# A fused two-layer graph network on one core: the second layer's bias written into PSUM by ScalarE, and block numbers read later on VectorE

**Trace summary.** One profiled execution on the slowest core, in us unless ns is written; L12 is line 12 of the kernel. 1 busy time (PEld: TensorE's weight loads), 2 busy tenths in 40 slices (PEclk: granted clock), 3 DMA queues, 4 the chain that ended last, 5 costly groups with the idle time before them and its releaser, 6 DMA issues. The chain is left out here.

```text
span 14433.6 us, 337836 instructions
## 1 busy us (share of the span) xinstructions
PE 10095.4 (70%) x82777; PEld 8680.3 (60%) x83480; DVE 9611.0 (67%) x39568; ACT 4328.9 (30%) x8019; POOL 6260.4 (43%) x6544
## 2 busy tenths in 40 slices
PE   2511555555555553999999999688888888887884
PEld 1311444444444442888888888577777766666663
DVE  7998666666666663555555555455599975559998
ACT  1300333333333331555555555544400002220000
POOL 0211777777777775222222222000067740007774
PEclk9755666666666666999999999899999999999997
DMA  4340333333333332333333333266667777763335
GB/s 143 100 145 14 61 61 61 61 61 61 61 61 61 61 61 38 104 105 105 104 105 105 105 105 104 84 193 191 191 197 205 204 143 91 91 91 99 103 103 89
DMA packets 1900253, 1490.55 MB, mean 103 GB/s; under 512 B 593919, under 2 KB 1704191, under 8 KB 1900023
## 3 DMA queue, kind: packets, MB, share of 16 engines
q1 hardware_dynamic: 1530231, 768.12, 21.3%
q0 software_dynamic: 313472, 683.21, 20.6%
q10 hardware_dynamic: 56448, 37.89, 0.8%
HBM read 866.89 MB, written 621.66 MB: 103 GB/s over the span
## 5 line engine op out<-in xcount | busy, mean ns | idle before, releaser
L719 POOL DMA_INDIRECT rec<-edge_dr,ixr x3328 | 3157.9, 949 | 1322.1 <-issue 882.3
L1100 POOL DMA_INDIRECT big_a<-row_dr,wix x960 | 907.6, 945 | 2465.9 <-PE ps_e L1223 1886.8
L823 PE MATMUL ps<-ident_b,hot_d 128*128 128x128 bf16 x3328 | 449.5, 279 | 2075.6 <-DVE dup L769 2071.3
L798 ACT ACTIVATE turned<-ps 128x1024 bf16<-128x1024 bf16 x832 | 851.2, 1023 | 2970.0 <-PE ps L825 2836.0
L1567 POOL DMA_INDIRECT big_a<-hop_dr,j_wix x960 | 952.2, 992 | 1558.7 <-issue 1407.6
L823 PEld LDWEIGHTS ps<-ident_b,hot_d 128*128 128x128 bf16 x3328 | 253.7, 120 | 2274.4 <-DVE dup L769 2208.5
L1567 POOL DMA_INDIRECT big_a<-hop_dr,g_wix x960 | 921.1, 959 | 1498.4 <-DVE g_wix L1574 1160.8
L840 PE MATMUL ps<-big_a,turned 128*128 x9984 | 1406.0, 294 | 0.0
L1629 PE MATMUL g_ps<-big_a,g_hot 128*128 128x128 f32 x7680 | 1105.1, 288 | 170.6 <-DVE g_hot L1588 99.1
L1631 PE MATMUL j_ps<-j_hot,big_a 128*65 128x128 f32 x7680 | 1037.8, 279 | 254.0 <-DVE j_hot L1588 158.3
L1588 DVE TENSOR_SCALAR j_hot<-iota_n,f_rel,f_w 128x128 f32<-128x128 f32 x3840 | 1153.4, 371 | 16.9 <-PE j_ps L1631 15.9
(11 more groups left out here) (334 smaller groups left out, 22631.2 us busy)
## 6 DMA issues: line engine op xcount, KB each, us to landing
row_dr<-rows SPq DMA_DIRECT2D x832, 260.0 KB
hop_dr<-big_a SPq DMA_DIRECT2D x832, 256.0 KB, 2.3
hop_dr<-big_a SPq DMA_DIRECT2D x832, 130.0 KB, 10.4
big_a<-p_dr SPq DMA_DIRECT2D x960, 96.0 KB, 1.9
ring<-in_edges SPq DMA_DIRECT2D x202, 320.0 KB, 3.4
rec<-edge_dr,ixr POOLq DMA_INDIRECT x3328
edge_dr<-ring SPq DMA_DIRECT2D x101, 320.0 KB, 3.7
big_a<-row_dr,wix POOLq DMA_INDIRECT x960
```

The costliest lines, as they stand in the source:

```text
L719: pool.indirect_dma_start(rec[:, r, t, :], None, edge_dr, bass.IndirectOffsetOnAxis(ap=ixr[:, r, t:t + 1], axis=0)).then_inc(s_rec[r], 16)
L798: act.activation(turned_sb[:, r % 2, :, :], turned_ps[r % 2], ACT.Copy).then_inc(s_cp, 1)
L823: pe.transpose(turned_ps[u][:, 0, t * P:(t + 1) * P], hot[:, u, t, :], ident_b[:, :])
L1100: pool.indirect_dma_start(gat[:, r, :, :].rearrange("p t w -> p (t w)"), None, row_dr, bass.IndirectOffsetOnAxis(ap=wix[:, r:r + 1], axis= ...
```

**Old kernel.**

- median of three runs: 14401.7 us (14398.69 to 14403.06)
- the profiled execution: 14435.17 us, span 14433.6 us
- TensorE busy, whole span: 10095.4 us (70%)
- VectorE busy, whole span: 9611.0 us (67%)
- ScalarE busy, whole span: 4328.9 us (30%)
- GpSimd busy, whole span: 6260.4 us (43%)
- message stage, 7500 to 8300 us: TensorE, VectorE, ScalarE busy: 763.42, 412.19, 433.56 us of 800
- granted TensorE clock there: 1.00
- DMA there: 37% busy, 105 GB/s

**Reference program.**

```python
h = jnp.maximum(_layernorm(x, axis=-1), 0.0)
# inside _L0_gnn_ref, row and col are the two ends of each edge:
edge_input = jnp.concatenate([x[row], x[col], edge_attr], axis=-1)
h = jax.nn.silu(edge_input @ eW1 + eb1)
m_ij = jax.nn.silu(h @ eW2 + eb2)
agg = jax.ops.segment_sum(m_ij, row, num_segments=x.shape[0])
```

**Patch.** The bias is kept in float32 on all partitions. At the start of the stage TensorE writes each of the four banks of the second layer once (`s_open`). From then on ScalarE copies the bias into the bank of group k + 2, after `silu_hid(k)`, and the four matmuls of `pre2` add onto what lies there; the bias matmul is gone. These banks are now four (4 to 7), and the turned one-hots and the sums have one bank each in place of two, so `transposes(k)` waits for the copy of group k - 1 and `sums(k)` for the addition of group k - 1. VectorE reads the block numbers of a chunk behind the chunk's first `one_hot` and ahead of its first `add`, where before it read them ahead of both. The preparation of a bf16 bias in three parts is gone.

```diff
@@ -1048,11 +1048,8 @@
                 assert at[0] <= NB * (2 * FO + 1)
                 return big_a[:, at[0] - words:at[0]]
 
-            w_f = sb("w_f2", [P, D], stack=st)
-            w_part = sb("w_part2", [P, 3, D], bf16, stack=st)
             w2 = from_a(D)
-            b2 = from_a(CH * D // 2).bitcast(bf16).rearrange("p (t f) -> p t f", f=D)
-            ones = from_a(P // 2).bitcast(bf16)
+            b2 = from_a(D)
             wix = sb("wix", [P, RING], i32, stack=st)
             gat = from_a(RING * R * ROW).rearrange("p (r t w) -> p r t w", r=RING, t=R)
             pt = from_a(RING * 3 * D // 2).bitcast(bf16).rearrange("p (r s f) -> p r s f", r=RING, s=3)
@@ -1062,9 +1059,10 @@
             hid = from_a(2 * R * P).rearrange("p (u e) -> p u e", u=2)
             msg = from_a(2 * R * (D + 1)).rearrange("p (u t f) -> p u t f", u=2, t=R)
             ps = st.enter_context(nc.psum_tensor("ps_e", [P, 8, 512], f32))
-            turned_ps = [ps[:, c, 0:R * P // 2].bitcast(bf16) for c in range(2)]
-            PRE1, PRE2, SUMS = 2, 4, 6
-            s_w, s_zero, s_wp = sem("e_weights"), sem("e_zeroed"), sem("e_weight_parts")
+            turned_ps = ps[:, 0, 0:R * P // 2].bitcast(bf16)
+            sums_ps = ps[:, 1, 0:D + 1]
+            PRE1, PRE2 = 2, 4
+            s_w, s_zero, s_open, s_bias = sem("e_weights"), sem("e_zeroed"), sem("e_opened"), sem("e_bias")
             s_wix, s_rel, s_hot = sem("e_windows"), sem("e_rel"), sem("e_hot")
             s_gat = [sem(f"e_gathered{r}") for r in range(RING)]
             s_pt = [sem(f"e_source{r}") for r in range(RING)]
@@ -1072,12 +1070,12 @@
             s_hid, s_mp, s_m, s_ag, s_add = sem("e_hid"), sem("e_pre2"), sem("e_msg"), sem("e_sums"), sem("e_added")
             s_turn, s_kept = sem("e_turn"), sem("e_kept")
             p_v = p_dr.rearrange("(b p) f -> b p f", p=P)
-            ZEROED = 4 + 3
+            ZEROED = 2
             block = st.enter_context(nc.Block())
 
             @block.sync
             def _(sp):
-                sp.dma_start(w_f[:, :], e_b2.partition_broadcast(P)).then_inc(s_w, 16)
+                sp.dma_start(b2[:, :], e_b2.partition_broadcast(P)).then_inc(s_w, 16)
                 sp.dma_start(w2[:, :], e_w2).then_inc(s_w, 16)
 
                 def load(i):
@@ -1108,19 +1106,9 @@
 
                 for r in range(RING):
                     window(r, r)
-                v.memset(b2[:, :, :], 0.0).then_inc(s_zero, 1)
-                v.memset(ones[:, :], 1.0).then_inc(s_zero, 1)
                 v.memset(big_b[:, :, :], 0.0).then_inc(s_zero, 1)
                 v.memset(deg1[:, :], 0.0).then_inc(s_zero, 1)
                 v.wait_ge(s_w, 32)
-                v.wait_ge(s_zero, 4)
-                for s in range(3):
-                    v.tensor_copy(w_part[:, s, :], w_f[:, :]).then_inc(s_wp, 1)
-                    v.wait_ge(s_wp, 2 * s + 1)
-                    v.tensor_tensor(w_f[:, :], w_f[:, :], w_part[:, s, :], ALU.subtract).then_inc(s_wp, 1)
-                    v.wait_ge(s_wp, 2 * s + 2)
-                for s in range(3):
-                    v.tensor_copy(b2[32 * s:32 * s + 1, :, :], w_part[32 * s:32 * s + 1, s, :].unsqueeze(1).to_broadcast([1, CH, D])).then_inc(s_zero, 1)
                 v.wait_ge(s_zero, ZEROED)
 
                 def one_hot(k, i, r, last):
@@ -1142,8 +1130,8 @@
                     v.wait_ge(s_ag, k + 1)
                     into = big_b[:, bass.ds(block_, 1), :].rearrange("p a f -> p (a f)")
                     wait(v, s_add, 2 * k)
-                    v.tensor_tensor(into, into, ps[:, SUMS + r % 2, 0:D], ALU.add).then_inc(s_add, 1)
-                    v.tensor_tensor(deg1[:, bass.ds(block_, 1)], deg1[:, bass.ds(block_, 1)], ps[:, SUMS + r % 2, D:D + 1], ALU.add).then_inc(s_add, 1)
+                    v.tensor_tensor(into, into, sums_ps[:, 0:D], ALU.add).then_inc(s_add, 1)
+                    v.tensor_tensor(deg1[:, bass.ds(block_, 1)], deg1[:, bass.ds(block_, 1)], sums_ps[:, D:D + 1], ALU.add).then_inc(s_add, 1)
 
                 def before_last(i):
                     return isinstance(i, int) and i == GF // RING - 2
@@ -1151,11 +1139,13 @@
                 def chunk(i):
                     first, last = isinstance(i, int) and i == 0, isinstance(i, int) and i == GF // RING - 1
                     skip = 1 if first else 0
-                    blocks = [None] * skip + numbers(v, s_row, i * RING - 1 + skip, RING - skip, NBR)
+
                     for r in range(RING):
                         k = i * RING + r
                         if not (last and r >= RING - 2):
                             one_hot(k + 2, i + (r + 2) // RING, (r + 2) % RING, last or (before_last(i) and r >= 2))
+                        if r == 0:
+                            blocks = [None] * skip + numbers(v, s_row, i * RING - 1 + skip, RING - skip, NBR)
                         if not (first and r == 0):
                             add(k - 1, (r - 1) % RING, blocks[r])
                 one_hot(0, 0, 0, False)
@@ -1173,19 +1163,24 @@
                 def copies(k, r):
                     act.wait_ge(s_tp, k + 1)
                     wait(act, s_z, k - 1)
-                    act.activation(turned_sb[:, r % 2, :], turned_ps[r % 2], ACT.Copy).then_inc(s_cp, 1)
+                    act.activation(turned_sb[:, r % 2, :], turned_ps, ACT.Copy).then_inc(s_cp, 1)
 
                 def silu_msg(k, r):
                     act.wait_ge(s_kept, k + 1)
                     wait(act, s_ag, k - 1)
                     act.activation(msg[:, r % 2, :, D], f_w[:, bass.ds(k, 1), :].rearrange("p a r -> p (a r)"), ACT.Copy).then_inc(s_m, 1)
                     act.wait_ge(s_mp, k + 1)
-                    act.activation(msg[:, r % 2, :, 0:D], ps[:, PRE2 + r % 2, :].rearrange("p (t f) -> p t f", f=D), ACT.Silu).then_inc(s_m, 1)
+                    act.activation(msg[:, r % 2, :, 0:D], ps[:, PRE2 + r, :].rearrange("p (t f) -> p t f", f=D), ACT.Silu).then_inc(s_m, 1)
 
                 def silu_hid(k, r):
                     act.wait_ge(s_z, k + 1)
                     wait(act, s_mp, k - 1)
                     act.activation(hid[:, r % 2, :], ps[:, PRE1 + r % 2, :], ACT.Silu).then_inc(s_hid, 1)
+
+
+                def bias(k, r):
+                    wait(act, s_m, (k - 3) * 2)
+                    act.activation(ps[:, PRE2 + r, :].rearrange("p (t f) -> p t f", f=D), b2[:, :].unsqueeze(1).to_broadcast([P, R, D]), ACT.Copy).then_inc(s_bias, 1)
 
                 def chunk(i):
                     last = isinstance(i, int) and i > 0
@@ -1196,6 +1191,12 @@
                         if not (isinstance(k, int) and k == 0):
                             silu_msg(k - 1, (r - 1) % RING)
                         silu_hid(k, r)
+                        if not (last and r >= RING - 2):
+                            bias(k + 2, (r + 2) % RING)
+                act.wait_ge(s_w, 32)
+                act.wait_ge(s_open, 1)
+                bias(0, 0)
+                bias(1, 1)
                 copies(0, 0)
                 looped_to_last(act, GF // RING, chunk)
                 silu_msg(GF - 1, RING - 1)
@@ -1204,12 +1205,16 @@
             def _(pe):
                 pe.wait_ge(s_w, 32)
                 pe.wait_ge(s_zero, ZEROED)
+                for r in range(RING):
+                    for t in range(R):
+                        last = pe.matmul(ps[:, PRE2 + r, t * P:(t + 1) * P], ident[:, :], ident[:, :], start=(t == 0), stop=True, skip_group_check=True)
+                last.then_inc(s_open, 1)
 
                 def transposes(k, r):
                     pe.wait_ge(s_hot, 2 * k + 2)
-                    wait(pe, s_cp, k - 1)
+                    wait(pe, s_cp, k)
                     for t in range(R):
-                        last = pe.transpose(turned_ps[r % 2][:, t * P:(t + 1) * P], hot_b[:, r % 2, t, :], ident_b[:, :])
+                        last = pe.transpose(turned_ps[:, t * P:(t + 1) * P], hot_b[:, r % 2, t, :], ident_b[:, :])
                     last.then_inc(s_tp, 1)
 
                 def pre1(k, i, r):
@@ -1225,18 +1230,17 @@
 
                 def pre2(k, r):
                     pe.wait_ge(s_hid, k + 1)
-                    wait(pe, s_m, (k - 1) * 2)
-                    pe.matmul(ps[:, PRE2 + r % 2, :], ones[:, :], b2[:, :, :].rearrange("p t f -> p (t f)"), start=True, stop=False, skip_group_check=True)
+                    pe.wait_ge(s_bias, k + 1)
                     for t in range(R):
-                        last = pe.matmul(ps[:, PRE2 + r % 2, t * D:(t + 1) * D], hid[:, r % 2, t * P:(t + 1) * P], w2[:, :], start=False, stop=True,
+                        last = pe.matmul(ps[:, PRE2 + r, t * D:(t + 1) * D], hid[:, r % 2, t * P:(t + 1) * P], w2[:, :], start=False, stop=True,
                                          skip_group_check=True)
                     last.then_inc(s_mp, 1)
 
                 def sums(k, r):
                     pe.wait_ge(s_m, k * 2 + 2)
-                    wait(pe, s_add, (k - 1) * 2)
```

(3 more changed lines are left out.)

**Outcome.** New time over old: 0.9784, so faster.

The changed kernel takes 14088.99 us (median of 4 runs, 14083.3 to 14097.38) against 14402.19 us of the kernel before in the same comparison. The ratio is 0.9784, with a 95% interval of 0.9772 to 0.9796: 313 us less. The forecast was 14060 us, 342 us less.

A forecast was written before the change was run, and what follows sets the result against it. The prediction took TensorE to bound the message stage. Removing the bias matmul (202 us) and the chunk-head wait (140 us) was to take 342 us off 14401.7 us, giving 14060 us, range 13990 to 14230.

The forecast's parts named there:

- TensorE bounds the stage: Message stage: TensorE busy for all but a few per cent, clock 1.00; 3.48 us a group, 3340 us for 960 groups.
- The bias matmul is worth 0.21 us a group, 202 us: Message stage, TensorE: the bias matmul holds it 0.21 us from its start to the next matmul's; times 960, 202 us.
- The wait at the chunk's head: Late one-hot behind VectorE's 1.68 us read: 0.66 us times 240 chunks, 158 us, or 127 us by transposes' idle time.
- The two terms: Message stage: 202 us for the bias matmul plus 140 us for the chunk-head wait, summed to 342 us off.
- The bias write fits into ScalarE's idle time: ScalarE, before the turned copy: a 0.60 us pass fits 0.69 us idle a group, about a tenth of a microsecond spare.
- The way to the slower side: ScalarE's PSUM bias write takes 1.2 us, messages come late, kernel near 14480 us; chance 0.04 of slower by over 0.2%.
- Single banks for the turned one-hots and the sums cost nothing: Message stage: the single banks wait only for things done most of a group before.
- VectorE's late addition does no harm: VectorE, read behind the one-hot: most of a group left to make it good, delayed sums needed only a group later.

**Why the prediction was close, and which term of it was too large.**

What the change does to the time, first. The message stage, 960 groups bound by TensorE, became 307 us shorter by its trace, and the kernel 313 us shorter by its times. The main cause is that TensorE's instruction stream lost two things: a bias matmul worth 0.160 us a group, and a wait worth 0.66 us, on average, in each chunk of four groups on a one-hot that came late from VectorE. With the moved read alone the kernel took 14235.7 us against 14392.1 us (156 us less), with the bias part alone 14277.7 us (114 us less), with both 14089.0 us against 14402.2 us (313 us less). The forecast was 342 us less. It was made of two terms that missed in opposite directions, 202 us for the bias matmul where it was 153 us, and 140 us for the wait where it was 159 us, so that its miss of 29 us is smaller than that of its larger term, by luck.

- **TensorE bounds the stage: right.** It was idle for under 5% of it before and for 1.3% after (1579.8 us busy of 1600), at a granted clock of 1.00 in both, the 2.4 GHz level.
- **The bias matmul is worth 0.21 us a group, 202 us: the size was off.** This is the term that made the forecast too low, by 49 us of its own. The distance from its start to the start of the next matmul was read right (0.215 us), but that distance is not what its removal gives back.
- **The wait at the chunk's head, 158 us or 127 us by the idle rows, a tenth of it to remain: right in kind, and nothing remained.** The read moved alone brought 156 us. The prediction let a tenth of it remain and took 140 us, 19 us less than the 159 us by which the intervals over the chunks' heads grew shorter. The distance between transposes (3.98 against 3.32 us) told its worth; the idle time beside the matmul row, 0.51 us where 0.66 us are lost, told less, since matmuls' ends are modelled.
- **The two terms were simply added: that held for the pair, though the bias part alone is worth less.** With the bias gone and the read still at the head, the chunk's first group stayed at 3.98 us, since VectorE's addition, read and one-hot set it, and 240 times 0.16 us, 38 us, of the bias's gain were lost. The parts alone make 114 + 156 = 270 us, together 313 us. The terms could be added because the moved read takes VectorE's chain off the path in the group where TensorE's saving would have been lost; the prediction did not ask for this and gave no reason for adding them.
- **The bias write fits into ScalarE's idle time, 0.69 us a group, with a tenth of a microsecond to spare: it fits, but not for that reason.** The 0.69 us are a mean over chunk heads with 1.2 us and ordinary groups with 0.52 us, less than the 0.597 us of the write. It fits because it starts 0.49 us after the SiLU ahead of it, whose record is 0.60 us long, and 0.03 us are left in 500 of 507 groups. The turned copy starts 0.42 us after the transposes' start in both kernels, and without the write the kernel took 14086.6 us, the same. That so little room was enough was luck.
- **The way to the slower side, a write of twice that length: it did not come.** The write of a broadcast row into PSUM takes 597 ns, as the SiLUs and the copy do. The time named for it does not follow from its own terms either: half a microsecond in each of 960 groups is 480 us, which on 14060 us makes 14540 us and not 14480 us.
- **Single banks for the turned one-hots and the sums cost nothing: right.** With the whole change in place and a matmul of 512 columns of zeros where the bias matmul stood, the gain was that of the moved read alone, 156.9 against 156.4 us, each against the kernel before on its own chip; by their traces the message stage takes 3181.2 and 3182.2 us.
- **VectorE's late addition does no harm: right.** The register load takes 0.975 us on VectorE's queue; behind the one-hot it runs where VectorE would wait for TensorE's sums anyway, and the chunk's first addition comes 0.55 us after the transposes' start, where those of other groups come after 0.31 to 0.40 us. The Trainium skill, "Runtime: NRT & Kernel Launch", section "Instruction fetch mechanics", has about 200 ns for each register of a TENSOR_LOAD; four would make 0.8 us, an estimate from the Trainium skill's figure. The trace has 0.975 us on VectorE's queue and 0.297 us for four numbers on SyncE's, so the measurement decides.

**What to carry to other kernels.**

The distance from an instruction's start to the next one's start can be more than what its removal brings, here 0.215 us against 0.160 us: look also at what runs hidden behind it, here a weight load, and at how closely such loads follow one another in the trace. An idle time that is a mean over unlike groups says little of any of them: look at the usual group, here 0.52 us and not 0.69 us. Where two engines take turns to bound a loop, a saving on one counts only in those groups where that engine is the bound; taking the other engine's wait away first, or with it, makes both savings whole. A register read belongs where its engine would wait for another one anyway, behind the work that others wait for.

**What the runs showed of the hardware that was not expected.**

An fp32 pass of 128 columns held TensorE 165 ns directly behind bf16 transposes of 128 columns, and 109 to 112 ns behind a bf16 matmul of 256 or 512 columns, and behind its like. Loads of fp32 weights for these passes started mostly 110 to 112 ns apart and never under 108 ns, those of bf16 weights for the transposes mostly 56 ns apart. So a filler matmul of 256 columns, which by itself holds 109 ns, cost 56 ns a group. One register load of four numbers took 0.975 us on VectorE's queue and 0.297 us on SyncE's.
